# Third token tile's softmax sums ahead of the last new P, its last projections behind the output-weight products, token halves at a stride of 128 and a third tile 120 wide

### What is the reference?

```python
# x: (8, 375, 23); T = 371 tokens of 128 channels for each batch
h = layer0(x)                      # windows of 5 frames @ W, relu, batch norm
h = h + attention(layernorm(h))    # Nystroem attention, 8 heads of 64, 64 landmarks, 6 steps of a pseudo-inverse
h = h + ffn(layernorm(h))

# pseudo-inverse, per head
for _ in range(6):
    xz = x @ z
    z = 0.25 * z @ (13 * I - xz @ (15 * I - xz @ (7 * I - xz)))
out = attn1 @ z @ (attn3 @ v)      # then + convolution of v, @ w_out + b_out

# ffn, N = 128 positions, value_weight (128, 128, 128)
distances = norm(x[:, :, None, :] - positions)
attn = softmax(scales / (distances + 0.1))
out = einsum('btn,btd,nde->bte', attn, x, value_weight) @ out_W.T + out_b
```

### What does the change do?

Four things: (1) VectorE's `sums1(2)` runs right behind `sums1(1)`, ahead of the last `new_p`; before it ran behind it. (2) `project(2, (2, 3))` on TensorE runs behind the gw products; before it ran ahead of them. (3) xhi and xlo hold their tiles at a stride of 128 elements, before 126. (4) In the ffn the third tile is 120 rows wide, which are all the tokens it has, before 126: products, weighing, additions, transposes and the last projection use `W[i]` where they used `R`.

Left out of the diff are places where `R` becomes `W[i]` in the same way.

```diff
--- before.py
+++ after.py
@@ -59,6 +59,7 @@
 XLOADS = (slice(0, 1), slice(1, 2), slice(2, 4), slice(4, 6), slice(6, 8))
 YTAFTER, PLAINAFTER = 5, 6
 FIRST = TILE - LEAD
+WIDTH = tuple(min(TILE, LEAD + T - i * TILE) for i in range(TILES))
 DBANK = (2, 3, 6, 7, 0, 1, 2, 3)
 WARMERS = 3
 OUT1 = (3, 7, 4)
@@ -132,7 +133,7 @@
 
 
         EARLY = 2 * TILES * HM + PAIRS * (TP + NK) + TILES * PAIRS * P + 3 * HM + 13 * PM
-        LATER = 2 * SUMS * GRP * P + ZR * CHUNK + 3 * TILES * P + 3 * TP
+        LATER = 2 * SUMS * GRP * P + ZR * CHUNK + 5 * TILES * P + TP
         early = ExitStack()
         vb = sb("vb", [P, TILES, HM], at=early)
         rest = sb("rest", [P, PAIRS, TP], at=early)
@@ -155,8 +156,8 @@
         zring = sb("zring", [P, ZR, CHUNK])
         u_tok = sb("u_tok", [P, TILES, P])
         u_t = sb("u_t", [P, TP])
-        xhi = sb("xhi", [P, TILES, TILE], F32R)
-        xlo = sb("xlo", [P, TILES, TILE], F32R)
+        xhi = sb("xhi", [P, TILES, P], F32R)
+        xlo = sb("xlo", [P, TILES, P], F32R)
         fa = sb("fa", [P, TILES, P])
         o_fin = sb("o_fin", [P, TILES, P])
         o_sum, o_t = u_tok, u_t[:].rearrange("p (i t) -> p i t", t=TILE)
@@ -207,6 +208,7 @@
             return slice(i * w, (i + 1) * w)
 
         R = slice(0, TILE)
+        W = [slice(0, w) for w in WIDTH]
 
         def by_block(v):
             return v.rearrange("p (a m) -> p a m", m=M)
@@ -250,7 +252,7 @@
 
         def part(i, g):
 
-            return acc[R, i % 2, g * GRP:(g + 1) * GRP, :]
+            return acc[W[i], i % 2, g * GRP:(g + 1) * GRP, :]
 
         def product_bank(i, c):
 
@@ -607,8 +609,6 @@
             step_y(ITERS - 1)
             pe.wait_ge(s["a1t_evac"], 1)
             a1_transposed(2, 5)
-            project(2, (2, 3))
-
 
             pe.wait_ge(s["uw_evac"], 1)
             pe.wait_ge(s["y_done"], ITERS)
@@ -617,6 +617,7 @@
                 mm = pe.matmul(bank[0 if p < 2 else 6][r, cols(p)], pY[ITERS % 2][r, p, :], uw[r, p, :], start=True, stop=True)
                 if hd % PAIRS == PAIRS - 1:
                     mm.then_inc(s["gw_mm"], 1)
+            project(2, (2, 3))
 
             def attention_out(i):
                 pe.wait_ge(s["a1t_evac"], TILES if i else 1)
@@ -650,9 +651,9 @@
                     if k:
                         pe.wait_ge(s["acc_step"], passes(i, c + 1 - YBANKS))
                     n = slice(c * GRP + 2 * k, c * GRP + 2 * k + 2)
-                    pe.matmul(half_to[R, 0:2 * P], xhi[:, i, :], v_hi[:, n, :], start=True, stop=False)
-                    pe.matmul(half_to[R, 0:2 * P], xhi[:, i, :], v_lo[:, n, :], start=False, stop=False)
-                    pe.matmul(half_to[R, 0:2 * P], xlo[:, i, :], v_hi[:, n, :], start=False, stop=True)\
+                    pe.matmul(half_to[W[i], 0:2 * P], xhi[:, i, W[i]], v_hi[:, n, :], start=True, stop=False)
+                    pe.matmul(half_to[W[i], 0:2 * P], xhi[:, i, W[i]], v_lo[:, n, :], start=False, stop=False)
+                    pe.matmul(half_to[W[i], 0:2 * P], xlo[:, i, W[i]], v_hi[:, n, :], start=False, stop=True)\
                         .then_inc(s["yf_mm"], 1)
 
             def products(i, first=0, last=CHUNKS):
@@ -679,9 +680,9 @@
                     if (i, c) == (TILES - 1, CHUNKS - 1):
                         last_product(to)
                         break
-                    pe.matmul(to[R, :], xhi[:, i, :], v_hi[:, cols(c, GRP), :], start=True, stop=False)
-                    pe.matmul(to[R, :], xhi[:, i, :], v_lo[:, cols(c, GRP), :], start=False, stop=False)
-                    pe.matmul(to[R, :], xlo[:, i, :], v_hi[:, cols(c, GRP), :], start=False, stop=True)\
+                    pe.matmul(to[W[i], :], xhi[:, i, W[i]], v_hi[:, cols(c, GRP), :], start=True, stop=False)
+                    pe.matmul(to[W[i], :], xhi[:, i, W[i]], v_lo[:, cols(c, GRP), :], start=False, stop=False)
+                    pe.matmul(to[W[i], :], xlo[:, i, W[i]], v_hi[:, cols(c, GRP), :], start=False, stop=True)\
                         .then_inc(s["yf_mm"], 1)
                     if i and c == 20:
                         turn_out(i - 1)
@@ -690,15 +691,15 @@
 
             def turn_out(i):
                 pe.wait_ge(s["o_sum_done"], PIECES * (i + 1))
-                pe.transpose(bank[6][:, 0:TILE], o_sum[R, i, :], ident[R, R]).then_inc(s["ot_mm"], 1)
+                pe.transpose(bank[6][:, W[i]], o_sum[W[i], i, :], ident[W[i], W[i]]).then_inc(s["ot_mm"], 1)
 
             def project_out(i):
                 pe.wait_ge(s["ot_evac"], i + 1)
-                pe.matmul(bank[7][R, 0:P], o_t[:, i, 0:TILE], out_wt, start=True, stop=True).then_inc(s["o_mm"], 1)
-
-            def turned_in(parts, start=False, stop=False):
+                pe.matmul(bank[7][W[i], 0:P], o_t[:, i, W[i]], out_wt, start=True, stop=True).then_inc(s["o_mm"], 1)
+
+            def turned_in(i, parts, start=False, stop=False):
                 for k, summand in enumerate(parts):
-                    mm = pe.matmul(bank[6][:, 0:TILE], summand, ident[R, R], is_transpose=True,
+                    mm = pe.matmul(bank[6][:, W[i]], summand, ident[W[i], W[i]], is_transpose=True,
                                    start=start and k == 0, stop=stop and k == len(parts) - 1)
                 return mm
 
@@ -707,15 +708,15 @@
                 act_chunks = weighed(i, CHUNKS - 1)[0]
                 n = additions(i, CHUNKS - 1) - 1
                 pe.wait_ge(s["z_act"], act_chunks)
-                turned_in([zring[R, n % ZR, cols(j)] for j in range(GRP)], start=True)
+                turned_in(i, [zring[W[i], n % ZR, cols(j)] for j in range(GRP)], start=True)
                 pe.wait_ge(s["accp"], n)
-                turned_in([part(i, 1)[:, j, :] for j in range(GRP)])
+                turned_in(i, [part(i, 1)[:, j, :] for j in range(GRP)])
                 pe.wait_ge(s["acc_step"], passes(i, CHUNKS - 2))
-                turned_in([part(i, 0)[:, j, :] for j in (0, 1)])
+                turned_in(i, [part(i, 0)[:, j, :] for j in (0, 1)])
                 pe.wait_ge(s["z_act"], act_chunks + 1)
-                turned_in([zring[R, (n + 1) % ZR, cols(j)] for j in (0, 1)])
+                turned_in(i, [zring[W[i], (n + 1) % ZR, cols(j)] for j in (0, 1)])
                 pe.wait_ge(s["acc_step"], passes(i, CHUNKS - 1, 1))
-                mm = turned_in([part(i, 0)[:, j, :] for j in (2, 3)], stop=True)
+                mm = turned_in(i, [part(i, 0)[:, j, :] for j in (2, 3)], stop=True)
                 mm.then_inc(s["ot_mm"], 1)
 
 
...
@@ -1029,9 +1030,9 @@
                         act.wait_ge(s["accp"], n - ZR + 1)
                     for j in range(GRP):
 
-                        to = part(i, 1 + m)[:, j, :] if m < written(i) else zring[R, n % ZR, cols(j)]
-                        ins = act.activation(to, product_bank(i, c)[R, cols(j)], ACT.Copy,
-                                             scale=fa[R, i, GRP * c + j:GRP * c + j + 1])
+                        to = part(i, 1 + m)[:, j, :] if m < written(i) else zring[W[i], n % ZR, cols(j)]
+                        ins = act.activation(to, product_bank(i, c)[W[i], cols(j)], ACT.Copy,
+                                             scale=fa[W[i], i, GRP * c + j:GRP * c + j + 1])
                     ins.then_inc(s["z_act"], 1)
                     if i == 0 and c in (23, 29):
                         position_exponentials(1 if c == 23 else 2)
...
@@ -1398,12 +1399,12 @@
                     sums1(0)
                 if k == 5:
                     sums1(1)
+                    sums1(2)
                 if k == ITERS - 1:
                     dve.wait_ge(s["e3_exp"], PAIRS)
                     dve.reciprocal(rr3[:], s3[:]).then_inc(s["rr3_done"], 1)
                     new_p(k)
                 if k == 5:
-                    sums1(2)
                     dve.wait_ge(s["uw_mm"], 2)
                     dve.wait_ge(s["rr3_done"], 1)
                     dve.tensor_tensor(uw[:], bank[6][:].rearrange("p (a c) -> p a c", c=P),
...
@@ -1485,7 +1486,7 @@
             for i in (1, 2):
                 dve.wait_ge(s["xhi_done"], i + 1)
                 dve.wait_ge(s["ut_copy"], i + 1)
-                dve.tensor_tensor(xlo[:, i, :], u_t[:, tile(i)], xhi[:, i, :].bitcast(F32), ALU.subtract)\
+                dve.tensor_tensor(xlo[:, i, W[i]], u_t[:, i * TILE:i * TILE + WIDTH[i]], xhi[:, i, W[i]].bitcast(F32), ALU.subtract)\
                     .then_inc(s["xlo_done"], 1)
 
             def softmax_sums_inverted():
...
```

More of the change, by code:

```diff
@@ L967, in high_tokens @@
             def high_tokens(i):
-                act.activation(xhi[:, i, :], bank[(5, 2, 3)[i]][:, 0:TILE], ACT.Copy).then_inc(s["xhi_done"], 1)
+                act.activation(xhi[:, i, W[i]], bank[(5, 2, 3)[i]][:, W[i]], ACT.Copy).then_inc(s["xhi_done"], 1)
             def token_squares(i):
@@ L1042, in turned @@
                 act.wait_ge(s["ot_mm"], i + 1)
-                act.activation(o_t[:, i, 0:TILE], bank[6][:, 0:TILE], ACT.Copy).then_inc(s["ot_evac"], 1)
```

(18 more changed lines are left out.)

### What does the profiler show before the change?

The page is one execution under the profiler, slowest core; times in us unless marked ns, Lnnn a source line. Parts: engine busy times, 40 slices in busy tenths (PEclk is TensorE's granted clock), DMA queues, the critical chain, the costliest instruction groups (busy, mean ns, idle before and its releaser), DMA issues.

```text
span 155.8 us, 3738 instructions; the slowest of 8 cores (154.4 to 155.8 us)
## 1 busy us (share of the span) xinstructions
PE 147.2 (94%) x1252; PEld 112.2 (72%) x1252; DVE 122.7 (79%) x409; ACT 118.0 (76%) x361; POOL 75.5 (48%) x87
## 2 busy tenths in 40 slices
PE   7778998999999999999799999999999999999992
PEld 3346974766666775998687688887787887777881
DVE  0148998798998966665558899998999898999891
ACT  3246996768689678787379999888888878887870
POOL 4005930047001020022720069999699985988970
PEclk9999999999999999999999999999999999999998
DMA  5898899999999999940089991000000000000000
GB/s 117 190 293 303 209 311 315 334 328 334 324 236 208 217 217 210 221 103 2 4 137 219 212 210 36 0 2 2 4 0 0 0 16 0 2 0 6 0 17 16
DMA packets 4238, 20.87 MB, mean 134 GB/s; under 512 B 469, under 2 KB 1576, under 8 KB 2040
## 3 DMA queue, kind: packets, MB, share of 16 engines
q0 software_dynamic: 2304, 16.78, 43.8%
q1 hardware_dynamic: 1765, 3.75, 9.1%
q10 hardware_dynamic: 150, 0.10, 0.2%
HBM read 20.44 MB, written 0.19 MB: 132 GB/s over the span
## 4 chain that ended last, share of the span: by engine, by line
PE 64%; ACT 10%; DVE 10%; POOL 5%; DMA 4%; issue 3%; SPq 1%; DVEq 0%; POOLq 0%
PE bank L682 11%; PE bank L684 11%; PE bank L683 10%; PE bank L453 7%; POOL acc L1138 5%; PE bank L398 5%; DMA win<-win_in 4%; PE bank L310 3%; PE bank L462 2%; ACT d L767 2%; PE bank L389 2%; PE bank L505 1%; PE bank L628 1%; PE bank L457 1%; DVE big_a L1184 1%
## 5 line engine op out<-in xcount | busy, mean ns | idle before, releaser
L1138 POOL TENSOR_TENSOR acc<-acc,zring 126x512 f32<-126x512 f32 x41 | 53.9, 1331 | 17.7 <-ACT zring L1033 15.5
L1033 ACT ACTIVATE zring<-bank,fa 126x128 f32<-126x128 f32 x168 | 47.5, 394 | 8.5 <-PE bank L684 8.4
L1512 DVE SCALAR_TENSOR_TENSOR acc<-bank,fa,acc 126x128 f32<-126x128 f32 x182 | 49.2, 341 | 2.8 <-PE bank L684 2.7
L682 PE MATMUL bank<-v_hi,xhi 128*126 128x512 f32 x95 | 38.2, 402 | 0.2 <-DVE acc L1509 0.2
L684 PE MATMUL bank<-v_hi,xlo 128*126 128x512 f32 x95 | 37.6, 396 | 0.0
L683 PE MATMUL bank<-v_lo,xhi 128*126 128x512 f32 x95 | 37.4, 394 | 0.0
L682 PEld LDWEIGHTS bank<-v_hi,xhi 128*126 128x126 f32 x95 | 17.7, 187 | 4.9 <-issue 0.9
L684 PEld LDWEIGHTS bank<-v_hi,xlo 128*126 128x126 f32 x95 | 17.7, 186 | 4.3
L683 PEld LDWEIGHTS bank<-v_lo,xhi 128*126 128x126 f32 x95 | 17.8, 187 | 4.1
L1098 POOL DMA_DIRECT2D v_lo<-vw x8 | 7.1, 1133 | 17.2 <-ACT v_lo L841 17.2
L841 ACT ACTIVATE v_lo<-v_hi 128x512 fp32r<-128x512 f32 x22 | 12.9, 624 | 0.0
(11 more groups left out here) (226 smaller groups left out, 265.6 us busy)
## 6 DMA issues: line engine op xcount, KB each, us to landing
v_hi<-vw POOLq DMA_DIRECT2D x8, 1024.0 KB, 18.6
v_lo<-vw POOLq DMA_DIRECT2D x8, 1024.0 KB, 16.5
pack_c<-pack_c_in SPq DMA_DIRECT2D x1, 1152.0 KB, 11.1
win<-win_in SPq DMA_DIRECT2D x3, 324.6 KB, 7.9
wqkt<-wqkt_in SPq DMA_DIRECT2D x1, 512.0 KB, 9.6
win<-win_in SPq DMA_DIRECT2D x2, 162.3 KB, 3.5
rows<-rows_in SPq DMA_DIRECT2D x1, 192.0 KB, 13.2
pack_b<-pack_b_in SPq DMA_DIRECT2D x1, 190.5 KB, 9.2
```

Of the source, the lines that this page charges most:

```text
L682: pe.matmul(to[R, :], xhi[:, i, :], v_hi[:, cols(c, GRP), :], start=True, stop=False)
L1033: ins = act.activation(to, product_bank(i, c)[R, cols(j)], ACT.Copy, scale=fa[R, i, GRP * c + j:GRP * c + j + 1])
L1138: pool.tensor_tensor(to, to, zring[R, n % ZR, :], ALU.add).then_inc(s["accp"], 1)
L1512: dve.scalar_tensor_tensor(to, prod, w, to, ALU.mult, ALU.add).then_inc(s["acc_step"], 1)
```

### How long did it take before?

| what | value |
|---|---|
| median of 3 runs | 173.61 us |
| the 3 runs | 157.31, 173.61, 174.68 us |
| profiled execution, its own time | 157.6 us |
| its span, slowest core | 155.8 us (154.4 to 155.8 on the 8 cores) |
| busy PE, DVE, ACT, POOL | 147.2, 122.7, 118.0, 75.5 us |
| last step Y: PE from 74.68 for 0.68, kept in pY by ACT until | 75.78 us |
| third tile turned (L516) on PE, from 76.28, for | 0.62 us |
| its projections (L505) on PE, from 76.74, for | 0.60 us |
| last chunk negated (L841) on ACT, from 75.69, for | 0.62 us |
| a1t of the third tile kept (L886) on ACT, from 76.94, for | 0.59 us |
| gw's first half kept (L956), second half (L1417), until | 78.35, 78.83 us |
| first ffn product (L682) on PE | 81.49 us |
| longest idle stretches of PE behind it, ahead of 88.49 and of 142.79 | 0.6, 0.5 us |
| weight load of an ffn product (126 columns), mean | 187 ns |
| granted TensorE clock, mean of the core | 0.997 |

### What happened to the run time?

Change in run time: -0.71%.

| | before | with the change |
|---|---|---|
| median of 6 runs | 165.53 us | 164.49 us |
| lowest run | 157.23 us | 155.91 us |
| profiled execution, its own time | 157.6 us | 155.91 us |
| its span | 155.8 us | 154.1 us |

The runs of both kernels lie on two levels (before 157.23 to 157.45 and 173.61 to 174.68, with the change 155.91 to 156.21 and 172.77 to 173.58), on the upper of which some cores are granted a clock of 0.82 of 2.4 GHz where the others have 1.00, so every ratio in this document compares runs of the lower level alone. The ratio is 0.9929, with a 95% interval from 0.9908 to 0.9951. That is about 1.1 us of 157.3: faster, and within 2%.

What follows compares the result with a forecast made beforehand. TensorE was taken to decide the time from 81.5 us on, so an earlier start counts. Attention products 1.0 us earlier and 0.1 us of wait gone: 157.3 - 1.0 - 0.1 = 156.2 us, range 154.8 to 174.0 us.

Steps and rivals of the forecast that it cites:

- a saving of 1.1 us: Whole kernel: attention products 1.0 us earlier plus perhaps 0.1 us of wait gone, taken from 157.3 us.
- the third tile's sums: VectorE ahead of the last new P: 0.68 and 0.20 us fit into 1.33 us idle, new P stays.
- The attention products: TensorE behind the last new P: they start near 77.5 instead of 78.50 us, 1.0 us earlier.
- The output-weight products: TensorE behind step Y and the tile's turn: they start near 75.85 instead of 77.27 us, 1.4 us earlier.
- the first half of gw: ScalarE negates a chunk and evacuates a1t first; gw then ends near 77.3 instead of 78.35 us, ahead of attention.
- The projections' move: TensorE at the inverse's end: 0.60 us of projections go behind the output-weight products, which can start earlier.
- wait for gw's second half: TensorE within the attention products: their short wait for it (78.83 us) goes as well, perhaps 0.1 us.
- Stride and width: Third ffn tile, 120 wide: only final transposes and projection gain, 0.1 us or less; weight loads of 187 ns stay hidden.
- The idle stretch of 0.6 us: TensorE's ffn products, 68.76 of 69 us busy: nothing else holds them for more than about 0.6 us.

### Why was the prediction right about the saving and wrong about the time it named?

**The number named was wrong in its footing.** The prediction worked out a saving of 1.1 us and named 156.2 us as the time. It had subtracted the saving from 157.3 us, the lowest of the three runs of before, although the time given for the kernel before was their median, 173.61 us. Measured were 164.49 us against 165.53 before, medians of six runs each, and a ratio of 0.9929. As a change of the median given, 156.2 us would have been a fall of 10%, which no term of the sum claimed and the prediction's own chances (0.89 for within 2%) contradicted. The step that failed is the last one, from saving to time: the saving has to be taken from the time that it will be compared with (173.61 - 1.1 = 172.5 us), or given as a ratio. The runs moved by the saving and no more: the three lowest of six lie at 155.91 to 156.21 us, where those of before lie at 157.23 to 157.45. The range given, 154.8 to 174.0 us, was wide enough for the whole spread of the runs, and so says nothing for the saving. That the two medians of six also lie 1.04 us apart is luck of the count, as in both kernels three runs of six were low, and each median is the mean of a low run and a high one.

**The sums are the main cause, and their term was right.** The prediction said that the third tile's sums fit into VectorE's idle time ahead of the last new P, and that this pulls the whole chain behind them forward. That is what happened, and it is the main cause. GpSimd, which can normalise the tile only when its sums are there, was done 0.75 us behind the start of new P instead of 2.38, and TensorE no longer stood idle for 0.93 us ahead of turning that tile. With the sums moved alone the kernel's ratio to before is 0.9924 (0.9895 to 0.9952), which can't be told from that of the whole change (0.9929, 0.9908 to 0.9951), and the first ffn product comes 0.96 us earlier after new P (6.77 instead of 7.73 us), of 1.08 us with the whole change. VectorE's wait ahead of new P shrank from 1.33 to 0.54 us and was never used up, so the path of the inverse paid nothing: the last new P starts 2.61 us behind the one before it, and did so after 2.62.

**The attention products came 1.0 us earlier, as forecast, in part by luck.** 4.74 us behind new P became 3.74. The output-weight products were forecast 1.4 us earlier and came 1.34 us earlier; a part of that is not passed on, since the projections now stand between them and the attention products. The overlap was not the forecast one: the prediction took the first half of gw, kept by ScalarE 3.5 us behind new P, as what comes last, with the projections hidden ahead of it. ScalarE had it kept after 3.31 us (at 76.53), and TensorE's own projections came last:

```profile
74.82 0.58 PE bank L518 x4
75.40 1.09 PE bank L617 x16
76.49 0.64 PE bank L507 x4
77.12 1.77 PE bank L629 x16
```

These are pieces of the chain that ended last, of the changed kernel (start, us, what): all TensorE, from the turned tile (L518) over the output-weight products (L617) and the projections (L507) to the attention products (L629), without a wait for another engine. The forecast had gw 0.2 us too late, and the projections filled just that time.

**The projections' move is worth about 0.1 us.** Putting the third tile's last projections behind the output-weight products, added to the sums' move, brings the first ffn product from 6.77 to 6.65 us behind new P: 0.05 us at the start of the attention products and 0.07 us of wait for gw's second half, which the prediction had put at "perhaps 0.1 us". Alone it brings 0.19 us (7.54 instead of 7.73 us): it only swaps the order of work that TensorE must do in any case, and fills a short wait.

**Stride and width bring nothing that can be told.** Forecast was 0.1 us or less, at the end alone. Alone they had a ratio of 0.9985 (0.9955 to 1.0015). The tail behind the last product went from 2.61 to 2.54 us. The prediction had the 120-wide tile's products gain nothing, as their weight loads are hidden; the loads went from 186 to 183 or 184 ns, and the third tile's products did take 0.05 to 0.1 us less in all (22.21 and 22.24 us instead of 22.29 to 22.31). None of it is left over the whole ffn.

**The start is passed on in full.** TensorE is busy for 68.8 of 69 us in the ffn in both kernels. The idle stretch of 0.6 us that the prediction allowed for was one of the weight loads; the products themselves sat idle for 0.19 us at most. From the first ffn product to the start of the last output operation it takes 71.99 us before and 71.90 after, a difference within the 71.84 to 71.99 us that the profiled kernels show for it. The 1.08 us ahead of the ffn therefore arrive at the end: 1.1 us in the ratio.

### What carries over to other kernels?

A small operation that stands behind a step of the critical chain on its engine may hold another chain that joins further down. Where the engine idles ahead of that step for longer than the operation takes, and its input is there, the move costs nothing. What it is worth is the wait that it ends where the chains join, and not the whole shift: GpSimd was done 1.63 us earlier behind new P, TensorE had waited 0.93 us for it, and the sums' move brought 0.96 us. Moving work to the other side of a product on the same busy engine is worth only the wait that it fills, so look whether there is one before you count its duration. And subtract a forecast saving from the very time that it will be compared with, or state it as a ratio.

### What did the runs show that was not expected?

The moves don't add up: 0.96 us for the sums and 0.19 us for the projections alone, 1.08 us for both. With the sums alone TensorE is through with the output-weight products at 76.80 us and starts the attention products at 76.94, so the projections, moved as well, find little more than 0.1 us of idle time to fill there, and the wait for gw's second half behind it.

The start of a stretch that no edit touches moved from run to run by up to 0.7 us (the last new P between 73.04 and 73.76 us in the seven profiles), two thirds of the effect; the first products of these profiles wait for the load of their input for up to 1.6 us. Only times counted from a common instruction could tell the small terms apart.
